# Six stages of a batch in one block, turns interleaved with the norm, and reordered rotary tile ends

## The diff under test

Every stage function returns its five engine programs and its norm, and `batch` puts the six after one another in one block; one set of semaphores serves the batch. `Norm` and `Turn` count on shared semaphores. A turn goes tile by tile as X is written. In the rotary tile ends the last group's turn back goes to bank 2, its scores are reduced by themselves and joined by a minimum of negated maxima, and the projection of the tile before no longer waits for the maximum; the later tiles have no spare matmuls there. Indentation and repeated lines are cut.

```diff
 class Turn:
     def pe(self, pe):
-        for k in range(DC):
-            for t in range(TT):
+        order = [(k, t) for k in range(DC) for t in range(TT)]
+        if self.after:
+            order.sort(key=lambda kt: kt[1])
+        for k, t in order:
+            if self.after and k == 0:
+                self.after.wait_x(pe, t + 1)
...
 def spare_in_norm(core, pe, norm, bank):
...
     spare(core, pe, bank, 4)
-    pe.wait_ge(norm.x_ready, 2)
-    spare(core, pe, bank, 3)
...
 def mlstm(core, which, name, head_eps, after, prefetch=None):
+    def sync(sp):
         if prefetch:
+            after.wait_var(sp, TT)
             prefetch(sp)
...
 def rope_attention(core, w_in, after):
+    NM2 = a.take(2, H1)
+    refined_bank = lambda it, g: 2 if g == last_group(it) else 0
...
             def turn_refined(it, g):
                 pe.wait_ge(rfc, n + 1)
-                if n >= 1:
+                if g == last_group(it):
+                    pe.wait_ge(tev, n + 1)
+                elif n >= 1:
                     pe.wait_ge(fa, n)
...
+            pe.wait_ge(w_in, 16)
             project(0)
...
                 turn_refined(it, last_group(it))
-                spare(core, pe, 2, 3)
-                pe.wait_ge(fa, base[it + 1])
-                spare(core, pe, 2, 5)
-                pe.wait_ge(mx, it + 1)
-                spare(core, pe, 2, 2)
+                if it == 0:
+                    spare(core, pe, 6, 3)
+                    pe.wait_ge(fa, base[it + 1])
+                    spare(core, pe, 6, 3)
                 if it >= 1:
                     pe.wait_ge(hs, 2 * base[it + 1] - 1)
                     out(it - 1)
...
             norm.wait_var(pe, TT)
             spare(core, pe, 0, 5)
-            pe.wait_ge(norm.x_ready, 2)
-            spare(core, pe, 0, 4)
...
-                add_refined(it, last_group(it) - 1)
-                add_refined(it, last_group(it))
                 running_max(it, last_group(it) - 2)
+                add_refined(it, last_group(it) - 1)
                 running_max(it, last_group(it) - 1)
-                running_max(it, last_group(it))
-                dve.wait_ge(gm, base[it + 1] - it - 1)
-                dve.tensor_reduce(NM[:, H1 * it:H1 * (it + 1)], GM.rearrange("p b h j -> p h b j"), AX.XY, ALU.max,
-                                  negate=True).then_inc(mx, 1)
+                dve.wait_ge(gm, base[it + 1] - 2 * (it + 1))
+                dve.tensor_reduce(NM2[:, 0, :], GM.rearrange("p b h j -> p h b j"), AX.XY, ALU.max, negate=True)
+                add_refined(it, last_group(it))
+                dve.wait_ge(fa, base[it + 1])
+                own(dve, dve.tensor_reduce(NM2[:, 1, :], SC[...].rearrange("p b h j -> p h b j"), AX.XY, ALU.max, negate=True))
+                dve.tensor_tensor(NM[:, H1 * it:H1 * (it + 1)], NM2[:, 0, :], NM2[:, 1, :], ALU.min).then_inc(mx, 1)
...
 def decoder(nc, dram):
             with core.semaphores():
-                layer0(core, b)
-            with core.semaphores():
-                layer1(core, b)
+                batch(core, b)
...
-def layer0(core, b):
+def batch(core, b):
-        sp.wait_ge(qkv_in, 16)
+    first = attention(core, b)
+    memory0 = mlstm(core, 0, "b", 1e-6, first.norm, first_experts)
+    experts = silu_experts(core, weights_in, memory0.norm, qkv)
+    second = rope_attention(core, qkv_in, experts.norm)
+    memory1 = mlstm(core, 1, "e", 1e-5, second.norm)
+    routing = route(core, b, memory1.norm)
+    with core.nc.Block() as block:
+        @block.tensor
+        def _(pe):
+            first.tensor(pe)
+            memory0.tensor(pe)
+            experts.tensor(pe)
+            second.tensor(pe)
+            memory1.tensor(pe)
+            routing.tensor(pe)
...
```

More of the change, by code:

```diff
@@ new lines, in mlstm, with sync, gpsimd @@
+    norm = Norm(core)
+    def sync(sp):
+        if prefetch:
+            after.wait_var(sp, TT)
+            prefetch(sp)
+    def gpsimd(pool):
+        core.own_pool(pool, pool.memset(XZ, 0.0))
+        turn.wait(pool)
+        for h in range(NH):
+            r = slice(64 * (h % 2), 64 * (h % 2) + 64)
+            pool.tensor_copy(XZ[r, h, :], core.XT[r, h // 2, :]).then_inc(xz, 1)
+        for h in range(NH):
+            n = slice(TT * h, TT * (h + 1))
+            pool.wait_ge(hv, h + 1)
+            pool.wait_ge(*((xz, NH) if h == 0 else (hr, h)))
+            pool.tensor_tensor(RS[:, n], RS[:, n], core.mhalf[:, 0:TT], ALU.pow).then_inc(hr, 1)
+        pool.wait_ge(hr, NH)
+        norm.all_pool(pool)
@@ new lines, in tensor, with columns, spread, scores @@
+    def tensor(pe):
+        turn.pe(pe)
+        turn.wait(pe)
+        for c in range(DC):
+            last = pe.matmul(ps[4][0:GATES, :], core.gate[which][:, c, :], core.XT[:, c, :], start=(c == 0), stop=(c == DC - 1))
+        last.then_inc(gates, 1)
+        spare(core, pe, 7, 5)
+        pe.wait_ge(absf, 1)
+        spare(core, pe, 7, 9)
+        pe.wait_ge(lnf, 1)
+        spare(core, pe, 7, 11)
+        pe.wait_ge(rows, 1)
+        def columns(bank, src):
+            for t in range(TT):
+                last = pe.transpose(bank[:, 4 * t:4 * t + 4], src[0:NH, t * P:(t + 1) * P],
+                                    core.ident[0:NH, 0:NH])
+            last.then_inc(cols, 1)
+        def spread(h):
+            if h >= 2:
+                pe.wait_ge(dd, TT * (h - 1))
+            if h >= 1:
+                pe.wait_ge(dg, h)
+            pe.matmul(ps[U[h % 2]][:, :], core.sel[0:NH, h, :], NMR[0:NH, :], start=True, stop=True)
+            pe.matmul(ps[M][:, :], core.sel[gc, h, :], NMR[gc, :], start=True, stop=False)
+            pe.matmul(ps[M][:, :], core.ident_bf[:, :], free(core.maskT_bf[:, :], (0, TT), (1, P)),
+                      start=False, stop=True).then_inc(nm, 1)
+        def scores(h):
+            pe.wait_ge(xz, h + 1)
+            for j in range(TT):
+                m = TT * h + j
+                if m >= 2:
+                    pe.wait_ge(cc, m - 1)
+                pe.matmul(ps[6 + m % 2][:, j * P:S], core.CT[:, h // 2, j * P:(j + 1) * P],
+                          XZ[:, h, j * P:S], start=True, stop=True).then_inc(qk, 1)
+        def values(h):
+            pe.wait_ge(cc, TT * (h + 1))
+            for it in range(TT):
+                for j in range(it + 1):
+                    o = offs[j] + (it - j) * P
+                    last = pe.matmul(ps[VB[h]][:, it * (DH + 1):(it + 1) * (DH + 1)], CC[:, h % 2, o:o + P],
+                                     core.CV[:, j, h, :], start=(j == 0), stop=(j == it))
+            last.then_inc(pv, 1)
+        columns(ps[6], NA)
+        spread(0)
+        pe.wait_ge(rows, 2)
+        columns(ps[7], NL)
+        pe.wait_ge(at, 1)
+        pe.wait_ge(en, 1)
+        for h in range(NH):
+            scores(h)
+            if h + 1 < NH:
+                spread(h + 1)
+            if h >= 1:
+                values(h - 1)
+        values(NH - 1)
+        spare(core, pe, 7, 4)
+        pe.wait_ge(hr, NH)
+        spare(core, pe, 7, 5)
+        pe.wait_ge(hn, NH)
+        spare(core, pe, 7, 5)
+        spare_in_norm(core, pe, norm, 7)
@@ new lines, in sync, with gates @@
+    def sync(sp):
+        after.wait_var(sp, TT)
+        for s in range(2):
+            sp.dma_start(BB[:, s, :], core.dram["b_e0"][s]).then_inc(g_in[s], 16)
+        router.store(sp)
+        def gates(e, s):
+            sp.dma_start(GB[:, s, :], row(core.dram["gates0"], e)).then_inc(g_in[s], 16)
+            sp.dma_start(BB[:, s, :], core.dram["b_e0"][e]).then_inc(g_in[s], 16)
+        with sp.Fori(0, pairs - 1) as i:
+            for s in range(2):
+                sp.wait_ge(uwl, 4 * i + (2 * s + 2))
+                sp.wait_ge(dwl, 4 * i + (2 * s + 2))
+                sp.dma_start(RAW[s], core.dram["w_e0"][2 * i + (2 + s)]).then_inc(w_in[s], 16)
+            for s in range(2):
+                sp.wait_ge(hf, 4 * i + (2 * s + 4))
+                gates(2 * i + (2 + s), s)
+        prefetch(sp)
@@ new lines, in tensor, with up_chunk, down_chunk @@
+    def tensor(pe):
+        turn.pe(pe)
+        turn.wait(pe)
+        router.pe(pe)
+        pe.wait_ge(parts.x_parts, 2)
+        def up_chunk(i, r):
+            pe.wait_ge(uwl, 4 * i + (r + 1))
+            pe.wait_ge(hf, 4 * i + (r + 1))
+            for kind in range(2):
+                last = parts.product(pe, ps[2 + 2 * (r % 2) + kind][:, :], r, lambda k: (kind * DC + k) * P,
+                                     lambda b, k: parts.X[b][:, k, :], range(DC), start=True, stop=True)
+            last.then_inc(up, 1)
+        def down_chunk(i, r, end):
+            pe.wait_ge(dwl, 4 * i + (r + 1))
+            pe.wait_ge(hl, 4 * i + (r + 1))
+            for d in range(DC):
+                last = parts.product(pe, ps[d][:, :], r, lambda k: (2 * DC + d) * P,
+                                     lambda b, k: parts.H[b][r % 2], (0,), stop=end)
+            last.then_inc(combine.sum if end else dn, 1)
+        up_chunk(0, 0)
+        up_chunk(0, 1)
```

(246 more changed lines are left out.)

1717 lines of the change are left out of this document (697 added, 1020 removed).

## The program it belongs to

```python
def _layernorm(x, axis=-1, eps=1e-05):
    m = jnp.mean(x, axis=axis, keepdims=True)
    v = jnp.var(x, axis=axis, keepdims=True)
    return (x - m) / jnp.sqrt(v + eps)
x = _layernorm(x + _L0_attn_ref(x, ...), axis=-1)
x = _layernorm(x + _L0_xattn_ref(x, ctx_1024, ctx_1024, ...), axis=-1)
x = _layernorm(x + _L0_ffn_ref(x, ...), axis=-1)
x = _layernorm(x + _L1_attn_ref(x, ...), axis=-1)     # the rotary stage
x = _layernorm(x + _L1_xattn_ref(x, ctx_1024, ctx_1024, ...), axis=-1)
x = _layernorm(x + _L1_ffn_ref(x, ...), axis=-1)
# in _L1_attn_ref: 16 heads of 64, rotary q and k
scores = jnp.einsum('bhid,bjhd->bhij', q, k) * scale
hdn = jax.nn.gelu(jnp.dot(combined, w1) + b1, approximate=False)   # combined: scores and kerple over heads
refined = jnp.dot(hdn, w2) + b2
scores = scores + kerple[None] + refined
weights = jax.nn.softmax(jnp.where(causal[None, None], scores, -jnp.inf), axis=-1)
return jnp.dot(out, w_o)                              # out: weights times v
```

## Baseline

| | us |
|---|---|
| median of three runs | 3161.45 (3160.41 to 3162.12) |
| the profiled execution's own time | 3167.01 |
| its span | 3165.1 |
| TensorE busy | 2708.5 (86%) |
| VectorE, ScalarE, GpSimd busy | 1705.3, 1498.1, 965.2 |
| mean granted clock | 0.947 |

### One profiled run, no edit

How to read it: one execution, slowest core, us unless ns; L and a number is a source line. 1 busy time by engine, 2 the same in 40 slices (tenths; PEclk the granted TensorE clock), 3 DMA queues, 4 the chain that set the end, 5 groups by cost and what they waited for, 6 DMA issues and landing times. The chain is left out here.

```text
span 3165.1 us, 46321 instructions
## 1 busy us (share of the span) xinstructions
PE 2708.5 (86%) x15756; PEld 1681.9 (53%) x15756; DVE 1705.3 (54%) x3591; ACT 1498.1 (47%) x3363; POOL 965.2 (30%) x928
## 2 busy tenths in 40 slices
PE   5989888987989888888989888879999888859993
PEld 2557444454557444444566444545565444439993
DVE  4653456754654456655644456646644466535555
ACT  4625256643634355625533465426442565426661
POOL 1026311212026311212045222220154222137772
PEclk9989999998989999999989999999989999979997
DMA  2003000001013000000012000010021000047773
GB/s 83 2 21 118 30 1 1 1 1 35 2 44 123 1 1 1 1 21 15 21 45 102 0 1 1 1 35 1 21 77 70 1 1 1 1 105 227 220 220 124
DMA packets 87315, 140.36 MB, mean 44 GB/s; under 512 B 30538, under 2 KB 49684, under 8 KB 86048
## 3 DMA queue, kind: packets, MB, share of 16 engines
q1 hardware_dynamic: 81392, 125.34, 12.8%
q0 software_dynamic: 5696, 12.11, 1.3%
HBM read 124.95 MB, written 12.61 MB: 43 GB/s over the span
## 5 line engine op out<-in xcount | busy, mean ns | idle before, releaser
L1873 POOL TENSOR_TENSOR work<-work,KF 128x512 f32<-128x512 f32 x160 | 203.2, 1270 | 692.2 <-PE ps L1930 691.3
L1188 PE MATMUL ps<-parts 128*128 128x512 f32 x1440 | 353.6, 407 | 26.4 <-DVE work L1363 16.4
L253 PE MATMUL ps<-ident_bf 128*128 128x512 bf16 x1092 | 283.1, 402 | 93.0 <-DVE work L2194 27.0
L1188 PEld LDWEIGHTS ps<-parts 128*128 128x128 f32 x1440 | 282.1, 198 | 100.8 <-issue 38.0
L1195 POOL TENSOR_TENSOR parts<-work,parts 128x256 fp32r<-128x256 f32 (+1 forms) x252 | 284.7, 1145 | 64.3 <-ACT parts L1643 42.0
L2181 DVE TENSOR_TENSOR work<-ps,TB 128x512 f32<-128x512 f32 x320 | 205.9, 685 | 121.1 <-PE ps L1943 120.2
L2108 ACT ACTIVATE work<-work 128x512 f32<-128x512 f32 x320 | 195.4, 631 | 128.4 <-DVE work L2181 128.2
L253 PEld LDWEIGHTS ps<-ident_bf 128*128 128x128 bf16 x1092 | 101.1, 102 | 259.4 <-DVE work L2194 34.9
L1943 PE MATMUL ps<-work,W1S 64*128 64x512 f32 x640 | 180.6, 640 | 15.9 <-DVE work L2181 15.7
L1951 PE MATMUL ps<-work,W2B 128*64 128x512 f32 x640 | 172.6, 616 | 17.7 <-ACT work L2093 17.6
L1195 DVE TENSOR_TENSOR parts<-work,parts 128x512 fp32r<-128x512 f32 x172 | 143.1, 832 | 55.6 <-ACT parts L1307 55.0
(11 more groups left out here) (306 smaller groups left out, 5405.7 us busy)
## 6 DMA issues: line engine op xcount, KB each, us to landing
work<-in_w_e_dram SPq DMA_DIRECT2D x184, 256.0 KB, 3.2
work<-in_w_e_dram SPq DMA_DIRECT2D x40, 768.0 KB, 4.4
work<-in_w_qkv_dram SPq DMA_DIRECT2D x4, 3072.0 KB
work<-gates_dram SPq DMA_DIRECT2D x32, 256.0 KB, 3.5
tokens_dram<-X SPq DMA_DIRECT2D x8, 512.0 KB, 3.8
work<-results_dram SPq DMA_DIRECT2D x8, 512.0 KB, 5.5
work<-in_x_dram SPq DMA_DIRECT2D x5, 512.0 KB, 6.8
R<-in_ctx_dram SPq DMA_DIRECT2D x4, 512.0 KB, 4.0
```

The source lines that it names most:

```text
L253: pe.matmul(core.ps[bank][:, :], core.ident_bf[:, :], free(core.ident_bf[:, :], (0, TT), (1, P)), start=True, stop=True)
L1188: last = pe.matmul(out, self.W[a][slot][:, at(k):at(k) + P], rhs(b, k), start=start and n == 1, stop=stop and n == 3 * len(ks))
L1873: pool.tensor_tensor(SC[:, 8 * g:8 * g + 8], SC[:, 8 * g:8 * g + 8], core.KF[:, v // 4:v // 4 + 8], ALU.add).then_inc(kf, 1)
```

## A guess before measuring

The prediction took ScalarE's wait for the output projection at the three later rotary tile ends to carry most of the sum: 3161.5 - 58 (later tile ends) - 5 (first tiles) - 30 (boundaries) = 3068 us; it predicted 3067 us, range 3040 to 3094.

## Measured

Run time went down by 2.9%.

The changed kernel takes 3068.97 us (median of four, 3061.02 to 3073.05) beside 3160.93 us before (median of four, 3153.65 to 3162.12), a ratio of 0.971 with a 95% interval from 0.969 to 0.9731. Its profiled execution took 3061.02 us, at a span of 3059.2 us. The mean granted clock of its four executions lay between 0.944 and 0.951, and the slower ones had the lower clock.

The account below looks back on a forecast made before the run.

Parts of the forecast that it names:

- main mechanism: Later rotary tile ends: projection starts behind the last transposes, not the maximum; exponentials' table load 4.9 us earlier.
- Tile ends, predicted 58 + 5 us: Rotary stage: twelve later tile ends give 58 us; four first tiles, by VectorE's chain shortened about 1.3 us, give 5 us.
- Boundaries, predicted 1.5 us each, 30 us in all: Stage boundaries, last root to first projection: 1.2 to 2.1 us each, five a batch, twenty in all; between batches unchanged.
- behind the last root only warm-up matmuls, transposes and a copy stay on the way: Stage boundaries: four warm-up matmuls (1 us), eight transposes (1.07 us) queued behind these, and a copy (0.59 us) stay.
- The way to end slower: Later tile ends, ten fewer warm-up matmuls: clock could stay at 1.2 GHz through probabilities, 190 us more, 3258 us; slower 0.02.

## Looking back

### Why the prediction was right in its sum and where its terms were off

The prediction gave 3067 us and the kernel takes 3069 us. Its main mechanism was right, and two of its terms were off in opposite directions.

**The main cause.** At the end of each rotary tile ScalarE cannot start the exponentials until the output projection of the tile before has been made, because the two share memory, and the kernel before held that projection back until the maximum was written. The change lets it run beside the maximum, whose chain on VectorE is shorter too. ScalarE's wait for the projection fell from 9.4 us to 4.3 us in each of twelve tiles, 61 us in all, and the shorter maximum chain in the four first tiles gave 6 us. With the old tile ends put back alone the kernel took 3148.7 us, 80 us over the changed kernel's 3069.0 us. With only the wait for the maximum put back ahead of the projection it took 3123.8 us, 55 us over. Some 40 us of these are the wait itself (3.3 us in each of twelve tiles, read where the projection ran at full speed); the other 13 us come from projections that ran slowly: eight of twelve there, without warm-up matmuls ahead of them, and two of twelve in the kernel before, which has them. VectorE's shorter chain makes the remaining 21 of the 61 us.

**Tile ends, predicted 58 + 5 us.** The prediction let the projection start behind the last transposes, take 3.62 us, and be the chain that ends last, with VectorE's new order a little shorter. All three came out: 5.1 us for a later tile (4.9 predicted), 1.4 us for a first one (1.3 predicted), 67 us by these waits. The rotary stages of the two profiles differ by more, 75 us, and the timed runs with and without the old ends by 80 us. What the waits do not account for is, as far as the traces show it, the clock. The rotary stages spent 75 us at TensorE's lower level before, 68 us after, and 89 us with the old ends put back. The changed kernel's own batches give the price: 310.6 us with 20.5 us at the lower level, 307.6 us with 13.7 us. By that, an estimate, the 20 us more with the old ends are worth 9 us, and 67 + 9 is near the 78 us by which those rotary stages are longer. As the kernel before has the same old ends and spent only 75 us there, this part belongs to a pair of executions and not surely to the tile ends.

**Boundaries, predicted 1.5 us each, 30 us in all.** This term was too large. From the last root of the norm to the copied XT twenty boundaries gave 22 us (1.1 us each), and with one block and the old tile ends the whole kernel gained only 0.2% to 0.5%, 7 to 16 us. With the turn held back until all four tiles are normed, and no barrier put back, the boundaries grew by 5 us where the clock did not change them. The other 16 us belong to the removed barriers and to the three or four warm-up matmuls taken out ahead of each turn; TensorE had stood idle at the barrier for 0.30 us at four boundaries of five and 1.25 us at the fifth, and three such matmuls take 0.64 us, but no run separates the two. Two steps failed. The first is that behind the last root only warm-up matmuls, transposes and a copy stay on the way: without a barrier GpSimd's memset for the next stage starts right behind the root, and VectorE's last write of X does not end before it (3.03 us for four writes, 1.58 us before). With the memset moved behind the turn of X the four writes took 1.58 us again. The memset costs 1.3 us at the boundary from rotary to memory, where the gain was thus 0.1 us instead of 1.5, and 0.4 us at the one into the first memory stage. The Trainium skill, SBUF — State Buffer, section "Who interferes with whom", says that VectorE in its two-port mode and GpSimd exclude each other for a whole instruction, and counts tensor_scalar among the operations that can enter that mode; the 1865 ns of one 408 ns write, which ends 0.15 us behind the memset, agrees, though no trace shows the write's mode. The second is that a boundary's gain reaches the end in full: with one block and the old ends 20 us by the rows became 9 us in the timed runs, and the profiles show more time at TensorE's lower level, 360 us against 335 us before. Whether the one block causes that, no run here shows.

**The way to end slower.** The prediction feared that with fewer warm-up matmuls the clock would stay low through the probabilities, for 190 us. It did not: 68 us at the lower level in the rotary stages after, 75 us before, and over the whole kernel 297 us after, 335 us before. The projection that filled the gap is the likely reason. Where it was held back and the spare matmuls were gone, TensorE stood idle for 3.07 us, and in eight of twelve tiles the projection took 5.1 to 5.4 us instead of 3.62 us. So the danger was real, but it cost 13 us there and not 190.

**What stays open.** Why TensorE falls to its lower level within a memory stage, and stays there while it is busy, in some executions and variants and not in others. It cost 4 to 9 us in a stage and, between executions of one kernel, up to 15 us (3153 us at a clock of 0.953, 3168 us at 0.945). That the sum came within 2 us is partly luck: the tile ends were put too low (by 4 us by their waits, by 17 us by the timed runs) and the boundaries too high (by 8 us by the rows, by 14 to 23 us by the timed runs), and these cancel.

### What to carry to other kernels

When an engine waits for two things at the end of a phase, look whether they stand one behind the other only by the order of an issuing engine: leaving out one wait ahead of a matmul group was worth 40 us of 3160 here, more than the one block, the interleaved turns and the fewer warm-up matmuls at the boundaries together (7 to 16 us). A barrier is also a fence between engines that disturb each other; before taking it out, look at what the idle engines will start at once, and whose work it will slow. And gains of a few tenths of a per cent have to be read against the clock of the same executions, since a program that is shorter by its waits can lose part of that again there, as here 20 us became 9.

### What the runs showed of the hardware

- One VectorE write of 128x256 f32, 0.41 us by itself, took 1.87 us beside a GpSimd memset of 1.80 us and ended 0.15 us behind it. With the GpSimd work moved, so that copies by GpSimd overlapped them, a tensor_scalar over 36x512 took 0.78 us for 0.41, and a scalar_tensor_tensor 0.96 us for 0.68.
- TensorE can sit at its lower level while it is busy, and not only around idle stretches: it stayed there for 20 us in a memory stage of the kernel before (14.00 us busy in the 14 us from 186 to 200, at a granted clock of 0.50). In the 12 us before it fell, from 170 to 182, it had been busy for 10.1 us.
- ScalarE's table load of 1.28 us ran ahead of the wait in the first tile, and only behind it in the later tiles, in both kernels: at 403.82 us, 2.4 us of idleness ahead of the first exponential, but at 454.85 us in the second tile, with the exponentials behind it at 456.14. In the first tile the first exponential waits for the maximum alone, in the later ones also for the projection and for the turned probabilities of the tile before. That leaves 1.28 us in each of twelve tiles; it was not tried.
